# Four-layer transformer kernel on eight cores: the 16-head attentions with two groups of heads in one set of 128 rows, and softmax sums from the exponentials' accumulation

### Which function is being tuned?

```python
def attention(q, k, v, mask):
    scores = jnp.einsum('bhqd,bhkd->bhqk', q, k) / jnp.sqrt(jnp.float32(HD))     # HD = 16
    scores = scores * mask - 10000.0 * (1.0 - mask)
    probs = jax.nn.softmax(scores, axis=-1)
    return jnp.einsum('bhqk,bhkd->bhqd', probs, v)
ctx = merge_heads(attention(split_heads(q), split_heads(k), split_heads(v), ltor_mask))
x = hidden_states + ctx @ w_ao + b_ao
...                              # the same again with encoder_states, cross_mask and w_co, then an MLP
```

### Which lines change?

Heads that differ in parity now share a tile of 32 rows: `context` of an even and of the following odd group accumulate into the same 128 rows (`vb` holds the even heads' values in the first 16 of 32 columns and the odd heads' in the last 16, with zeros in the other half). So there are two results instead of four, in natural channel order, and `joined` uses the unpadded weights. The sums come from `accum_out` of the exponentials, for two groups at once. `result_out` and `sums` are gone; `spread_out`, a copy of the spread reciprocals on ScalarE, is new, and `context(1)` waits for the first of them. `normed` reads the result in PSUM. The order of the calls changes with it.

```diff
-        ctmp = [xT[:, n, :] for n in range(2)]
-        ctxA = cut(z_a, 11264, NG, T)
+        vb_quarters = cut(z_a, 13312, TC, NH // 2, 4, HD)
+        rin_rows = [xT[:, n, :] for n in range(2)]
+        ctxA = cut(z_a, 11264, EC, T)
...
+        def spread_bank(e):
+            return ps[:, 0, 0:T] if e else ps[:, OUT_BANK, T:2 * T]
...
             def context(g):
                 n = n0 + g
+                half = g % 2
...
-                if n:
-                    pe.wait_ge(S("at_c"), n)
+                if half == 0 and n:
+                    pe.wait_ge(S("at_c"), n // 2)
+                if g == 1:
+                    pe.wait_ge(S("at_rows"), EC * a + 1)
                 for kc in range(2):
                     for j in range(HPG):
-                        m = pe.matmul(ps[tile_rows(j), OUT_BANK, 0:T], vb[:, kc, head_of(g, j), :], pT[HPG * (g % 2) + j][:, kc, :],
-                                      start=(kc == 0), stop=(kc == 1))
+                        m = pe.matmul(ps[tile_rows(j), OUT_BANK, 0:T], vb[:, kc, head_of(g, j), :], pT[HPG * half + j][:, kc, :],
+                                      start=(half == 0 and kc == 0), stop=(half == 1 and kc == 1), skip_group_check=True)
...
-            def sums(g):
-                pe.wait_ge(S("at_o"), n0 + g + 1)
-                for q in range(TC):
-                    m = pe.matmul(ps[:, OUT_BANK, T + HPG * q:T + HPG * (q + 1)], ctmp[g % 2][:, q * P:(q + 1) * P],
-                                  head_spread[:, 0:P:HP], start=True, stop=True)
-                m.then_inc(S("at_e_full"), 1)
-            def spread(g):
-                pe.wait_ge(S("at_wide"), n0 + g + 1)
+            def spread(e):
+                pe.wait_ge(S("at_wide"), EC * a + e + 1)
                 for q in range(TC):
-                    m = pe.transpose(ps[:, OUT_BANK, T + q * P:T + (q + 1) * P], rin_wide[g % 2][:, q * P:(q + 1) * P], ident[:, :])
+                    m = pe.matmul(spread_bank(e)[:, q * P:(q + 1) * P], rin_wide[e][:, q * P:(q + 1) * P], ident[:, :],
+                                  start=(e == 1 and q == 0), stop=True, is_transpose=True, skip_group_check=True)
...
-            def joined(k):
-                pe.wait_ge(S("at_c"), n0 + k + 1)
+            def joined(e):
+                pe.wait_ge(S("at_c"), EC * a + e + 1)
                 for c in range(TC):
-                    m = pe.matmul(banks[c][:, 0:E], ctxA[:, k, c * P:(c + 1) * P], out_pad[a][:, k, :], start=False,
-                                  stop=(k == NG - 1))
+                    m = pe.matmul(banks[c][:, 0:E], ctxA[:, e, c * P:(c + 1) * P], out_w[a][:, e, :], start=False,
+                                  stop=(e == EC - 1))
...                                   # TensorE's order
             transposes(1, 1)
-            sums(0)
             scores(2)
             transposes(1, 2)
             part_of(4)
             transposes(1, 3)
-            spread(0)
             transposes(2, 0)
             part_of(5)
+            spread(0)
             transposes(2, 1)
             scores(3)
             context(1)
             transposes(2, 2)
             transposes(2, 3)
-            sums(1)
-            part_of(6)
-            spread(1)
+            part_of(6, (0,))
             transposes(3, 0)
             transposes(3, 1)
             context(2)
             transposes(3, 2)
-            sums(2)
             transposes(3, 3)
-            spread(2)
+            part_of(6, (1,))
             residual_in()
+            spread(1)
             context(3)
             joined(0)
-            sums(3)
             joined(1)
-            spread(3)
-            joined(2)
-            joined(3)
...                                   # ScalarE
-                    m = s.activation(part, part, ACT.Exp, bias=nmx[n % 3][:, TC * j + q:TC * j + q + 1], scale=-1.0)
+                    m = s.activation(part, part, ACT.Exp, bias=nmx[n % 3][:, TC * j + q:TC * j + q + 1], scale=-1.0,
+                                     accum_out=sums[g // 2][:, q, j, g % 2:g % 2 + 1])
...
-            def result_out(g):
...
-                s.activation(ctmp[g % 2], ps[:, OUT_BANK, 0:T], ACT.Copy).then_inc(S("at_o"), 1)
+            def spread_out(e):
+                s.wait_ge(S("at_r_full"), EC * a + e + 1)
+                s.activation(rin_rows[e], spread_bank(e), ACT.Copy).then_inc(S("at_rows"), 1)
...                                   # result_out(0), (2) and (3) leave ScalarE's order
             exps(2, 3)
-            result_out(1)
+            spread_out(0)
             turned(2, 2)
...
             turned(3, 3)
-            result_out(3)
+            spread_out(1)
...                                   # VectorE
-            def inverted(g):
-                v.wait_ge(S("at_e_full"), n0 + g + 1)
-                v.reciprocal(rin[g % 2], ps[:, OUT_BANK, T:T + TC * HPG]).then_inc(S("at_rin"), 1)
-            def normed(g):
-                v.wait_ge(S("at_r_full"), n0 + g + 1)
-                v.tensor_tensor(ctxA[:, g, :], ps[:, OUT_BANK, T:2 * T], ctmp[g % 2], ALU.mult).then_inc(S("at_c"), 1)
+            def inverted(e):
+                v.wait_ge(S("at_p"), HPG * (n0 + 2 * e + 2))
+                v.reciprocal(rin[e].rearrange("p q n -> p (q n)"), sums[e].rearrange("p q j h -> p (q j h)")).then_inc(S("at_rin"), 1)
+            def normed(e):
+                v.wait_ge(S("at_rows"), EC * a + e + 1)
+                v.wait_ge(S("at_o_full"), n0 + 2 * e + 2)
+                v.tensor_tensor(ctxA[:, e, :], ps[:, OUT_BANK, 0:T], rin_rows[e], ALU.mult).then_inc(S("at_c"), 1)
...                                   # GpSimd's order
-            pool_split(g, first + 2)
-            pool_split(g, first + 3)
-            pool_split(g, first + 4)
+            for n in range(2, LOOP_PARTS):
+                pool_split(g, first + n)
             widened(0)
-            pool_split(g, first + 5)
-            pool_split(g, first + 6)
             pool_split(g, first + 7)
             widened(1)
-            widened(2)
             pool_split(g, first + 8)
-            widened(3)
```

More of the change, by code:

```diff
@@ L64 @@
     ('x', [P, TC * E]), ('ctxT', [P, EC * T]), ('cols', [P, NCOL]), ('ident', [P, P]), ('rows', [1, NROW * E]),
-    ('consts', [P, P + HC]), ('v_rows', [P, 2 * D2 + KV_SLICES]), ('centre', [P, (S0 + 2) * P]), ('sel', [1, P]),
+    ('consts', [P, HC]), ('v_rows', [P, 2 * D2 + KV_SLICES]), ('centre', [P, (S0 + 2) * P]), ('sel', [1, P]),
     ('maa_w1', [P, EC * MIX * RANK]), ('maa_w2a', [P, E]), ('maa_w2b', [RANK, E]), ('dec_w1', [P, EC * DEC]),
     ('dec_w2', [DEC, E]), ('w0', [P, 8 * EC * E]), ('wkv', [KV_SLICES, P, 2 * EC * E]),
-    ('qk', [P, 4 * EC * E]), ('wv', [P, 2 * EC * E]), ('out_pad', [P, 2 * NG * E]),
+    ('qk', [P, 4 * EC * E]), ('wv', [P, 2 * EC * E]), ('out_w', [P, 2 * EC * E]),
     ('m_self', [P, TC * T]), ('m_cross', [P, TC * T]), ('w1', [P, EC * F]), ('w2', [P, FC * E]),
@@ L187, in build @@
         ident = sb("ident", [P, P])
-        consts = sb("consts", [P, P + HC])
+        consts = sb("consts", [P, HC])
         cols = sb("cols", [P, NCOL])
@@ L221, in cut @@
             return v.rearrange(f"p ({' '.join(names)}) -> p {' '.join(names)}", **dict(zip(names, shape)))
-        head_spread = consts[:, 0:P]
-        head_mean = consts[:, P:P + HC]
+        head_mean = consts[:, :]
         v_rows_f32 = cut(z_a, 13842, 2 * D2 + KV_SLICES)
@@ L255, in build @@
         wv = [cut(z_w, 4096 + 512 * n, EC, E) for n in range(2)]
-        out_pad = [cut(z_w, 5120 + 1024 * n, NG, E) for n in range(2)]
+        out_w = [cut(z_w, 5120 + 512 * n, EC, E) for n in range(2)]
         w1 = cut(z_w, 2048, EC, F)
@@ L266, in build @@
         vb = cut(z_a, 13312, TC, NH, HP)
-        ctmp = [xT[:, n, :] for n in range(2)]
+        vb_quarters = cut(z_a, 13312, TC, NH // 2, 4, HD)
+        rin_rows = [xT[:, n, :] for n in range(2)]
         rin_wide = [xn[:, n, :] for n in range(2)]
-        ctxA = cut(z_a, 11264, NG, T)
-        rin = [cut(z_a, 14400 + TC * HPG * n, TC * HPG) for n in range(2)]
+        ctxA = cut(z_a, 11264, EC, T)
+        sums = [cut(z_a, 14360 + 2 * TC * HPG * e, TC, HPG, 2) for e in range(EC)]
+        rin = [cut(z_a, 14400 + 2 * TC * HPG * e, TC, 2 * HPG) for e in range(EC)]
         nmx = [cut(z_a, 14336 + TC * HPG * n, TC * HPG) for n in range(3)]
@@ L536, in sp_loads @@
                     sp.dma_start(z_w[:, 4096:5120], d['wv']).then_inc(S("l1_in"), 16)
-                    sp.dma_start(z_w[:, 5120:7168], d['out_pad']).then_inc(S("l1_in"), 16)
+                    sp.dma_start(z_w[:, 5120:6144], d['out_w']).then_inc(S("l1_in"), 16)
                 if j == 10:
@@ L1232, in spread @@
                 m.then_inc(S("at_r_full"), 1)
-            def joined(k):
-                pe.wait_ge(S("at_c"), n0 + k + 1)
+            def joined(e):
+                pe.wait_ge(S("at_c"), EC * a + e + 1)
                 for c in range(TC):
```

(57 more changed lines are left out.)

### What does the profiler show before the change?

How to read it: one execution, slowest core, us unless ns; L and a number is a source line. 1 busy time by engine, 2 the same in 40 slices (tenths; PEclk the granted TensorE clock), 3 DMA queues, 4 the chain that set the end, 5 groups by cost and what they waited for, 6 DMA issues and landing times.

```text
span 369.5 us, 6854 instructions; the slowest of 8 cores (368.9 to 369.5 us)
## 1 busy us (share of the span) xinstructions
PE 362.3 (98%) x2454; PEld 307.3 (83%) x2454; DVE 205.4 (56%) x539; ACT 196.7 (53%) x479; POOL 148.8 (40%) x178
## 2 busy tenths in 40 slices
PE   8999999999999999999999999999999999999997
PEld 6588889988868887889789999878999998887776
DVE  4589655479826886302345656534665654028930
ACT  3256234368933798251656655442756662527832
POOL 2235223654322652342347756552658745000010
PEclk9999999999999999999999999999999999999999
DMA  7998825612310500049993000074000000000000
GB/s 194 287 294 264 251 85 141 192 42 57 87 59 0 141 4 2 2 135 271 332 316 142 0 4 0 2 237 135 0 3 1 2 0 2 0 2 0 4 2 14
DMA packets 9381, 34.21 MB, mean 93 GB/s; under 512 B 1058, under 2 KB 2180, under 8 KB 7428
## 3 DMA queue, kind: packets, MB, share of 16 engines
q1 hardware_dynamic: 9348, 33.77, 31.2%
HBM read 33.64 MB, written 0.13 MB: 91 GB/s over the span
## 4 chain that ended last, share of the span: by engine, by line
PE 84%; DVE 11%; issue 2%; ACT 1%; DMA 1%; POOL 0%; DVEq 0%; ACTq 0%; POOLq 0%
PE ps L1650 8%; PE ps L1630 7%; PE ps L403 7%; PE ps L1661 6%; PE ps L653 5%; PE ps L1611 5%; PE ps L1641 4%; PE ps L380 3%; PE ps L630 3%; DVE z_a L1414 3%; DVE z_a L1009 3%; PE ps L1186 2%; PE ps L2051 2%; PE ps L1238 2%; PE ps L1200 2%
## 5 line engine op out<-in xcount | busy, mean ns | idle before, releaser
L1848 POOL TENSOR_TENSOR z_a<-z_a,z_w 128x512 f32<-128x512 f32 x32 | 33.1, 1039 | 45.6 <-DVE z_w L1782 45.6
L1716 ACT ACTIVATE z_a<-ps,z_w 128x257 f32<-128x257 f32 x64 | 30.0, 473 | 18.8 <-DVE z_w L1774 18.8
L1725 ACT ACTIVATE z_a<-ps 128x512 f32<-128x512 f32 x32 | 19.2, 599 | 30.0 <-PE ps L1641 30.0
L1630 PE MATMUL ps<-kv_zone,z_w 128*128 128x257 f32 x128 | 33.2, 382 | 0.2
L609 POOL TENSOR_TENSOR w_lo<-z_s,w_hi 128x512 fp32r<-128x512 f32 x22 | 28.1, 1279 | 13.0 <-ACT w_hi L604 5.4
L1650 PE MATMUL ps<-z_a,kv_zone 128*128 128x256 f32 x128 | 33.0, 380 | 0.0
L1792 DVE TENSOR_SCALAR w_hi<-ps,cols 128x256 fp32r<-128x256 f32 x32 | 15.5, 484 | 27.5 <-PE ps L1650 27.5
L1774 DVE TENSOR_REDUCE z_w<-ps 128x2 f32<-128x514 f32 x32 | 22.2, 693 | 13.5 <-PE ps L1630 13.5
L1323 ACT ACTIVATE z_a<-z_a 128x256 f32<-128x256 f32 x64 | 27.9, 502 | 0.7 <-DVE z_a L1414 0.5
L1630 PEld LDWEIGHTS ps<-kv_zone,z_w 128*128 128x128 f32 x128 | 22.0, 190 | 2.8 <-DVE z_w L1765 1.0
L1405 DVE SCALAR_TENSOR_TENSOR ps<-ps,z_a 128x512 f32<-128x512 f32 x32 | 21.1, 694 | 5.2 <-PE ps L1186 5.2
(11 more groups left out here) (278 smaller groups left out, 922.1 us busy)
## 6 DMA issues: line engine op xcount, KB each, us to landing
z_s<-wkv_dram SPq DMA_DIRECT2D x32, 256.0 KB, 3.8
z_w<-w_dram SPq DMA_DIRECT2D x2, 1024.0 KB, 7.3
z_s<-wq_dram SPq DMA_DIRECT2D x1, 2048.0 KB, 9.1
z_a<-wo_dram SPq DMA_DIRECT2D x1, 2048.0 KB, 17.7
z_a<-wq_dram SPq DMA_DIRECT2D x1, 2048.0 KB, 13.6
z_w<-wo_dram SPq DMA_DIRECT2D x1, 2048.0 KB, 19.6
z_a<-fc_dram SPq DMA_DIRECT2D x2, 1024.0 KB, 23.4
z_s<-l_w_dram SPq DMA_DIRECT2D x2, 1024.0 KB, 12.1
```

The source lines that it names most:

```text
L1630: m = pe.matmul(ps[:, 2 * (h % 2) + q, 0:KEYS], qT[(h // 2) % 2][:, h % 2, q * P:(q + 1) * P], kT[a][:, h, :], start=True, stop=True)
L1716: m = s.activation(pr[h % 2][:, q, :], ps[:, 2 * (h % 2) + q, 0:KEYS], ACT.Exp, bias=small["neg"][h % 2][:, q:q + 1], accum_out=small["sum ...
L1848: g.tensor_tensor(part, part, wide(small["inv"][h % 2], 2, [P, TC, T]), ALU.mult).then_inc(S("l2_norm"), 1)
```

### How long did it take before?

| what | value |
|---|---|
| time, median of 3 | 371.47 us (371.41 to 371.85) |
| profiled execution, its own span | 369.5 us, slowest of 8 cores (368.9 to 369.5) |
| granted TensorE clock, mean of each core | 0.999 to 1.000 |
| busy in the span | PE 98%, PEld 83%, DVE 56%, ACT 53%, POOL 40% |
| chain that ended last | PE 84%, DVE 11%, issue 2%, ACT 1% |
| 76.5 to 110 us, in the first attention | of 33.5 us: PE 32.75, DVE 24.44, ACT 24.96, POOL 14.71 busy |
| 118 to 151.2 us, in the second attention | of 33.2 us: PE 31.93, DVE 23.83, ACT 25.21, POOL 14.29 busy |
| spread transposes (L1231), whole span | 16 matmul instructions, 3.2 us busy |

### Did it help?

The kernel needs nearly the same time, 0.16% more.

The changed kernel took 372.38 us in the median of 20 executions (371.42 to 372.87), the kernel before 371.50 us; the ratio is 1.0016, 95% interval 1.0009 to 1.0023: slower by 0.16%. The quotient of the two medians is larger, 1.0024, because the median of the changed kernel lies in the upper of two clusters; the means are 372.18 and 371.61 us.

The account below looks back on a forecast made before the run. TensorE was taken as fullest, ScalarE and VectorE close behind. Per attention, about 2.2 us loop delay less 1.9 us in the tail, plus 0.1 us for semaphores, gave +0.4: 371.5 + 0.8 = 372.3 us, range 368.6 to 374.6.

Parts of the forecast that it names:

- TensorE is the fullest engine, but ScalarE pays: Attention stages: TensorE fullest; each exponential's accumulator read holds ScalarE 0.10 us, 3.2 us per attention, against 0.7 us of copies saved.
- About 10 us come off TensorE over two attentions: All sums products (4.3 us), half the output products (of 8.3 us) and half the spread transposes leave TensorE.
- ScalarE reaches the spread copy at about 140.4: Second attention: ScalarE, free at 139.7 before, gets 16 reads (1.6 us) more and one copy less before the spread copy.
- The product of the second group of heads waits for the spread copy, starts near 141.0, and the copy out of PSUM behind it near 142.8: Second attention: group 1's product, begun at 138.90 before, takes 1.07 us, its transposes 0.6; the following copy stood at 140.60.
- Behind the last copy 1.9 us come back: Each attention's tail: output products give 1.9 us, sums and spread about 0.8, less 0.8 for a half slice moved there.
- the delay of the loop: After group 1's late product, everything following in the attention's loop inherits about 2.2 us, none of it made up.
- Net +0.4 us per attention: Loop delay less the tail's gain gives +0.3 us, plus 0.1 us for later semaphores, in each attention.
- The strongest way to the other side: the wait is hidden and the tail's gain is kept, 366.7 us if all holds, 369 if half does: TensorE reaches the product earlier; both attentions keep the tail's 1.9 us and some 0.5 us of the loop; faster overall 0.33.

### Why the time came out as it did, and what the prediction had right and wrong

The main cause of the measured 0.9 us (372.38 against 371.50 us) is TensorE's clock on single cores. In each attention the change puts a wait (1.58 and 1.66 us) in front of the product of the second group of heads, since that product now waits for the spread copy, a copy of the reciprocals of the softmax sums on ScalarE. In 11 of 20 executions, one or two cores had a mean granted clock of 0.995. Executions without such a core took 371.42 to 371.77 us, median 371.65, so that the clock accounts for 0.7 us of the 0.9. With the wait filled by three products whose result is never read, the kernel took 371.45 us, and none of 10 executions had a low clock; run beside it, the changed kernel had one in 5 of 10, and the kernel with only its later waits filled in 8 of 12. No profiled execution of the changed kernel itself had such a core. One of the kernel with its later waits filled, which keeps this wait of 1.66 us, had: there the clock fell from 2.4 to 1.2 GHz (granted 0.50) at the end of that wait and stayed there for about 3.4 us, and the core's second attention took 1.36 us longer.

The Trainium skill, page "TensorE: Matmul & The Clock Gate", section "Part 1: The HAM clock gate", has the array run at half rate, 1.2 GHz, after idle time, and the chip watch the activity without regard to when a kernel starts. The granted 0.50 behind the wait agrees with the first. The second would let the same wait be caught in some executions and not in others; the runs show it in about half (16 of 30), but none shows that this is why. The page puts the fall behind a longer idle time than the 1.66 us measured here, and the measurement decides.

The second cause is why the saved products gave nothing even at full clock: ScalarE. The attentions went from 36.18 and 36.61 us to 36.33 and 36.54, +0.08 us together, although TensorE was busy 6.2 us less in the whole span. The exponentials now also give the softmax sums, by 64 accumulator reads, one behind each exponential on ScalarE, and these take back what was saved. Without them (and without the softmax division) the changed kernel took 368.79 us; added alone to the kernel before they made its attentions 2.0 us longer. The place of the spread copy in ScalarE's order costs as much: with it moved ahead of one slice copy and two exponentials, reads kept, the kernel took 368.63 us. The reads do not act through that place alone. They cost 2.0 us in the kernel before, where the product of that group waits for no copy, and of the 1.27 us that the second attention of the changed kernel gained without them, 0.53 us came ahead of the waiting product and 0.75 us behind the copy that follows it.

The prediction was 372.3 us with a range of 368.6 to 374.6, and slower as the likeliest. The time and the sign came out so, but by luck in good part: its own sum was 0.7 us too long, and the low clock, which was not in it, added 0.7 us.

- "TensorE is the fullest engine, but ScalarE pays": right. An accumulator read was counted at 0.10 us of ScalarE's queue. In the changed kernel the next exponential starts 0.09 to 0.10 us after a read's start (121.78 to 121.88).
- "About 10 us come off TensorE over two attentions": the three groups of instructions fell by 10.2 us (4.3 us of sums products, 4.3 of output products, 1.6 of spread transposes), but TensorE's busy time by 6.2. A group's busy time overlaps its neighbours' (in the kernel before, the sums product at 140.83 us lasted 0.51 us, and the next instruction started at 141.20), and the changed kernel's transposes are busy 19.9 us instead of 18.8. The rest of the difference is not taken apart.
- "ScalarE reaches the spread copy at about 140.4": the terms given for it (free at 139.7, 16 reads add 1.6, one copy goes) make about 140.9. The copy started at 140.58, which is 140.2 when counted from the attention's first scores, as they came 0.37 us later in the profiled core. So the figure was nearly right and its sum was not: in that stretch ScalarE had stood idle 0.30 us before and not at all after, and the rest was not taken apart.
- "The product of the second group of heads waits for the spread copy, starts near 141.0, and the copy out of PSUM behind it near 142.8": right, 141.12 and 142.81 in the trace. Counted from the first scores, though, both were 1.85 us later than before, where 2.1 and 2.2 had been forecast. Another quarter came behind it: the last copy was 2.11 us later, where 2.2 to 2.3 had been forecast.
- "Behind the last copy 1.9 us come back": 2.19 us did. This term missed by 0.3 us and the delay of the loop by 0.2, both to the same side.
- "Net +0.4 us per attention", so 0.8 us: wrong as a size. It was +0.15 us in the first and -0.07 us in the second. At full clock the kernel takes 371.4 to 371.8 us, within 0.2 us of before by the medians (371.65 against 371.50).
- Missed: the clock. The prediction found the wait of TensorE and priced it only as delay. The 0.7 us that its sum had too much and the 0.7 us by which the low clock raised the median happen to be alike.
- "The strongest way to the other side: the wait is hidden and the tail's gain is kept, 366.7 us if all holds, 369 if half does": with the spread copy moved up, where the wait shrank to 0.20 us, it was 368.6 us. So this mechanism was right, and its condition, a shorter way to that copy, was not met by the change as it stands.

### What carries over to other kernels?

When work moves from TensorE to another engine's queue, follow that queue to the first place where TensorE waits for it: here a start that came 1.46 us earlier made the attention 1.46 us shorter, and one line moved in ScalarE's order was worth 3.75 us of the median (2.9 us of it in the two attentions, most of the rest in the clock), which made the kernel 0.76% faster than before. Price a new wait of TensorE twice, as delay and as a possible fall of its clock, and read the list of executions with each core's clock before explaining a median. Where a wait can't be removed, work put into it must fit: three unread products kept the clock at no cost, six overran the wait and cost 2.2 us.

### What did the runs show of the hardware that was not expected?

- In the core whose fall was profiled, TensorE's clock fell to 1.2 GHz behind an idle time of 1.66 us, in a stretch in which TensorE had been busy 0.34 of 2 us, and stayed there about 3.4 us though TensorE was busy again at once. In the changed kernel, with such a wait in each attention, 16 of 30 executions had a core with a low clock. By cores it is rare: 18 of 240.
- No single wait of that length stood ahead of the fall in another profiled core: with only the reads added to the kernel before, the clock fell behind a stretch from 147 to 149 us in which TensorE was busy 0.53 and 0.83 of each microsecond, with no wait longer than 0.47 us. No filling was tried there.
- An accumulator read is shown as 194 ns but delays what follows by 0.10 us, since it overlaps the next instruction (read at 121.78, next exponential at 121.88). Of 6.4 us that 64 reads occupy by this count, the end saw 2.0 us in the kernel before and 2.9 us in the changed one.
- A float32 product of 256 columns took 0.47 us when twelve matmul instructions followed each other (2.8 us for six products).
